# Routing of the first attention stage in groups of four batches, with the expert weights split in its first steps

## What was changed

The pipeline gets a period of four steps and two more kinds of pieces: "turns" pass the group and the position in it, "fours" run once in four steps for a group of four batches. Routing works on groups: logits of four batches stand side by side in one bank, and each VectorE instruction takes 32, 64 or 256 elements in place of 8, 16 or 64. TensorE's count for a group adds the earlier batches of the group with further matmuls. `sent` and `slot` hold all 32 batches, and no piece waits for a scatter; `sent` lies in the memory of `W1_hi`, which is written in the next stage. Scatters have lag 14 in place of 9, and GpSimd's steps are all written out. The experts' weights are loaded in steps 0 to 7, three 256 KB parts in each, and split with lag 2, in steps 2 to 9.

```diff
+TURN = 4
+TE = TURN * E0
...
-def pipeline(eng, pieces, n, lead):
-    def step(half, parity):
-        for lag, work in pieces:
-            h, p = half + (parity - lag) // 2, (parity - lag) % 2
-            if isinstance(half, int) and not 0 <= 2 * h + p < n:
+def pipeline(eng, pieces, n, lead, period=2):
+    def step(at, turn):
+        for lag, work, *kind in pieces:
+            q, i = at + (turn - lag) // period, (turn - lag) % period
+            if isinstance(at, int) and not 0 <= period * q + i < n:
                 continue
-            work(h, p)
+            if not kind:
+                work(q * (period // 2) + i // 2, i % 2)
+            elif kind[0] == "turns":
+                work(q, i)
+            elif i == period - 1:
+                work(q)
     for t in range(lead):
-        step(t // 2, t % 2)
-    with eng.Fori(lead // 2, n // 2) as half:
-        for parity in range(2):
-            step(half, parity)
-    for t in range(n, n + max(lag for lag, _ in pieces)):
-        step(t // 2, t % 2)
+        step(t // period, t % period)
+    if lead < n:
+        with eng.Fori(lead // period, n // period) as at:
+            for turn in range(period):
+                step(at, turn)
+    for t in range(n, n + max(piece[0] for piece in pieces)):
+        step(t // period, t % period)
...
-        xn1, xn1T, sent = sb("xn1", [P, 2, P]), sb("xn1T", [P, 2, P]), sb("sent", [P, 2, P])
+        xn1, xn1T = sb("xn1", [P, 2, P]), sb("xn1T", [P, 2, P])
+        sent = g.W1_hi[:, 0:2 * NB * P].bitcast(F32).rearrange("p (b d) -> p b d", d=P)
...
+        gt, eq, rank = sb("gt", [P, TE * E0]), sb("eq", [P, TE * E0]), sb("rank", [P, TE])
...
-                b = 2 * h + p
-                flat = g.w0[:, :, :].rearrange("p k f -> p (k f)")
-                for first, of in (SHIFT * SPLIT_PART, g.d_w_up0), ((SHIFT + UP_PARTS) * SPLIT_PART, g.d_w_down0):
-                    part = E0 * of.shape[2] // NB
-                    sp.dma_start(flat[:, ds(part * b + first, part)],
-                                 of.rearrange("p e f -> p (e f)")[:, ds(part * b, part)]).then_inc(g.weights0_in, 16)
+                b = 2 * h + p
+                if not isinstance(b, int) or b >= N_SPLIT // AT_ONCE:
+                    return
+                for k in range(AT_ONCE * b, AT_ONCE * b + AT_ONCE):
+                    of, k0 = (g.d_w_up0, 0) if k < UP_PARTS else (g.d_w_down0, UP_PARTS)
+                    sp.dma_start(g.w0[:, SHIFT + k, :], of.rearrange("p e f -> p (e f)")[:, SPLIT_PART * (k - k0):SPLIT_PART * (k - k0 + 1)]).then_inc(w0_in[b], 16)
             sp.dma_start(g.b_col, g.b_col0[:, :, :]).then_inc(b_col_out, 16)
-            pipeline(sp, [(0, load_ctx), (0, load_expert_weights)], NB, 2)
+            pipeline(sp, [(0, load_ctx), (0, load_expert_weights)], NB, 8)
...
-            def scatter(h, p):
-                b = 2 * h + p
+            def scatter(q, i):
+                b = TURN * q + i
                 wait_apart(g, pool, sent_ready, b + 1)
-                wait_apart(g, pool, routed, b + 1)
+                wait_apart(g, pool, routed, q + 1)
                 for c in range(2):
-                    nc.gpsimd.indirect_dma_start(g.xs[:, :], bass.IndirectOffsetOnAxis(slot[:, p, c:c + 1], 0),
-                                                 sent[:, p, :], None).then_inc(scattered[p], 16)
-            pipeline(pool, [(3, qk_affine), (2, qkv_scale), (6, x1_scale), (0, x_scale), (4, add_bo), (9, scatter)], NB, 12)
-            for p in range(2):
-                pool.wait_ge(scattered[p], 32 * (NB // 2))
+                    nc.gpsimd.indirect_dma_start(g.xs[:, :], bass.IndirectOffsetOnAxis(slot[:, b, c:c + 1], 0), sent[:, b, :], None).then_inc(scattered, 16)
+            pipeline(pool, [(3, qk_affine), (2, qkv_scale), (6, x1_scale), (0, x_scale), (4, add_bo), (14, scatter, "turns")], NB, NB, TURN)
+            pool.wait_ge(scattered, 32 * NB)
...
             def choose(part):
-                def work(h, p):
-                    b = 2 * h + p
-                    st = Steps(dve, rank_steps, 9, b, (0, 1, 2, 4, 5, 6, 7)[part])
+                def work(q):
+                    st = Steps(dve, rank_steps, 10, q, (0, 1, 2, 3, 5, 6, 7, 8)[part])
                     if part == 0:
-                        dve.wait_ge(lg_exp, b + 1)
+                        dve.wait_ge(lg_exp, q + 1)
                     else:
                         st.wait()
-                    gtv, eqv = (x[:, p, :].rearrange("p (e f) -> p e f", e=E0) for x in (gt, eq))
+                    gtv, eqv = (x[:, :].rearrange("p (b e f) -> p b e f", b=TURN, e=E0) for x in (gt, eq))
                     if part == 0:
-                        st(V.reciprocal(erec[:, p, :], esum[:, p, :]))
+                        st(V.tensor_reduce(esum[:, :], of(ex[:, :]), AX, ALU.add))
                     elif part == 1:
-                        st(V.tensor_scalar(pr[:, p, :], ex[:, p, :], erec[:, p, :], None, ALU.mult))
+                        st(V.reciprocal(erec[:, :], esum[:, :]))
                     elif part == 2:
-                        other, own = bcast(pr[:, p, :].unsqueeze(1), P, E0, E0), bcast(pr[:, p, :].unsqueeze(2), P, E0, E0)
+                        st(V.tensor_tensor(of(pr[:, :]), of(ex[:, :]), bcast(erec[:, :].unsqueeze(2), P, TURN, E0), ALU.mult))
+                    elif part == 3:
+                        other, own = bcast(of(pr[:, :]).unsqueeze(2), P, TURN, E0, E0), bcast(of(pr[:, :]).unsqueeze(3), P, TURN, E0, E0)
                         st(V.tensor_tensor(gtv, other, own, ALU.is_gt))
                         st(V.tensor_tensor(eqv, other, own, ALU.is_equal))
-                    elif part == 3:
-                        st(V.tensor_tensor(eq[:, p, :], eq[:, p, :], g.consts[:, C_LT:C_LT + E0 * E0], ALU.mult))
                     elif part == 4:
-                        st(V.tensor_tensor(gt[:, p, :], gt[:, p, :], eq[:, p, :], ALU.add))
+                        st(V.tensor_tensor(of(eq[:, :]), of(eq[:, :]), bcast(g.consts[:, C_LT:C_LT + E0 * E0].unsqueeze(1), P, TURN, E0 * E0), ALU.mult))
                     elif part == 5:
-                        st(V.tensor_reduce(rank[:, p, :], gtv, AX, ALU.add))
+                        st(V.tensor_tensor(gt[:, :], gt[:, :], eq[:, :], ALU.add))
+                    elif part == 6:
+                        st(V.tensor_reduce(rank[:, :], gt[:, :].rearrange("p (e f) -> p e f", f=E0), AX, ALU.add))
                     else:
-                        st(V.tensor_tensor(chosen[:, p, :].rearrange("p (c e) -> p c e", c=2), bcast(rank[:, p, :].unsqueeze(1), P, 2, E0),
-                                           g.consts[:, C_K:C_K + 2 * E0].rearrange("p (c e) -> p c e", c=2), ALU.is_equal))
-                        wait_free(dve, counted, b, 2)
-                        st(V.tensor_scalar(picked[:, p, :], rank[:, p, :], 1.5, None, ALU.is_lt))
+                        st(V.tensor_tensor(chosen[:, :].rearrange("p (b c e) -> p b c e", b=TURN, c=2), bcast(of(rank[:, :]).unsqueeze(2), P, TURN, 2, E0),
+                                           bcast(g.consts[:, C_K:C_K + 2 * E0].rearrange("p (c e) -> p c e", c=2).unsqueeze(1), P, TURN, 2, E0), ALU.is_equal))
+                        if not (isinstance(q, int) and q < 1):
+                            dve.wait_ge(counted, q)
+                        st(V.tensor_scalar(picked[:, :], rank[:, :], 1.5, None, ALU.is_lt))
                 return work
...
             def give_slots(part):
-                        dve.wait_ge(counted, b + 1)
-                        dve.wait_ge(rank_steps, 9 * b + 9)
-                        st(V.tensor_tensor(place[:, p, :], psR[:, 8:8 + E0], g.run[:, :], ALU.add))
+                        dve.wait_ge(counted, q + 1)
+                        dve.wait_ge(rank_steps, 10 * q + 10)
+                        st(V.tensor_tensor(of(place[:, :]), of(psR[:, TE:2 * TE]), bcast(g.run[:, :].unsqueeze(1), P, TURN, E0), ALU.add))
                         return
...
-                        if not (isinstance(b, int) and b < 2):
-                            dve.wait_ge(scattered[p], 32 * h)
-                        V.tensor_copy(g.slotf[:, ds(b, 1), :].rearrange("p a c -> p (a c)"), slotf[:, p, :])
-                        V.tensor_copy(slot[:, p, :], slotf[:, p, :]).then_inc(routed, 1)
+                        V.tensor_copy(slot[:, own, :].rearrange("p b c -> p (b c)"), g.slotf[:, own, :].rearrange("p b c -> p (b c)")).then_inc(routed, 1)
                 return work
...
-                if not isinstance(b, int) or b < NB - N_SPLIT // AT_ONCE:
+                if not isinstance(b, int) or b >= N_SPLIT // AT_ONCE:
                     return
-                for k in range(AT_ONCE * (b - NB) + N_SPLIT, AT_ONCE * (b + 1 - NB) + N_SPLIT):
+                for k in range(AT_ONCE * b, AT_ONCE * b + AT_ONCE):
...
+            fours = "fours"
```

(146 more changed lines are left out.)

## The program it belongs to

```python
x = x + xattn0(layernorm(x), ctx)            # 16 heads, q, k and v normalised
probs = softmax(layernorm(x) @ router_w.T)   # 8 experts
token_probs, idx = top_k(probs, 2)
for e in range(8):                           # out = w2 @ (gelu(wg @ x) * (w1 @ x))
    acc += expert_e(layernorm(x)) * gate_e   # gate_e: a token's probability for e, if chosen
x = x + acc                                  # then the second attention and 64 experts
```

## Baseline

| quantity | before |
|---|---|
| median of 3 runs | 1165.09 us (1162.02 to 1166.38) |
| profiled execution: time, span | 1166.14 us, 1164.0 us |
| VectorE busy in the span | 859.4 us (74%) |
| TensorE busy in the span | 939.7 us (81%) |
| ScalarE busy, GpSimd busy | 754.7 us (65%), 599.4 us (51%) |
| mean granted TensorE clock | 0.893 of full speed |

### One profiled run, no edit

The page is one execution under the profiler, slowest core; times in us unless marked ns, Lnnn a source line. Parts: engine busy times, 40 slices in busy tenths (PEclk is TensorE's granted clock), DMA queues, the critical chain, the costliest instruction groups (busy, mean ns, idle before and its releaser), DMA issues. The chain is left out here.

```text
span 1164.0 us, 29006 instructions
## 1 busy us (share of the span) xinstructions
PE 939.7 (81%) x8184; PEld 590.6 (51%) x8185; DVE 859.4 (74%) x2603; ACT 754.7 (65%) x1671; POOL 599.4 (51%) x701
## 2 busy tenths in 40 slices
PE   3787878787776238888887269999999999999998
PEld 1555556465554127777776144454545454545443
DVE  3799888888897656676667269787878787876754
ACT  2676666666666336566665137878787869787775
POOL 3456565656563212122121647777676767655554
PEclk9988787878786569999999569999999999999999
DMA  6111101111100022332333200001000000000000
GB/s 170 29 31 40 42 29 38 31 36 32 35 14 13 17 65 62 89 84 82 90 81 96 73 21 4 17 1 28 1 26 3 25 4 16 13 1 10 1 10 19
DMA packets 68970, 43.00 MB, mean 37 GB/s; under 512 B 13024, under 2 KB 66336, under 8 KB 68768
## 3 DMA queue, kind: packets, MB, share of 16 engines
q1 hardware_dynamic: 64800, 33.71, 10.5%
q0 software_dynamic: 4096, 8.40, 2.5%
HBM read 29.47 MB, written 12.62 MB: 36 GB/s over the span
## 5 line engine op out<-in xcount | busy, mean ns | idle before, releaser
L1111 POOL TENSOR_TENSOR hid_lo<-hid,hid_hi 128x512 f16<-128x512 f32 x192 | 238.3, 1245 | 146.6 <-ACT hid_hi L1449 143.5
L1273 DVE TENSOR_TENSOR hid<-psum,act_out 128x512 f32<-128x512 f32 x256 | 173.7, 685 | 104.4 <-ACT act_out L1442 36.9
L1442 ACT ACTIVATE act_out<-psum 128x512 f32<-128x512 f32 x256 | 152.5, 596 | 75.4 <-PE psum L1594 72.7
L1449 ACT ACTIVATE hid_hi<-hid 128x512 f16<-128x512 f32 x256 | 159.9, 625 | 16.6 <-DVE hid L1273 15.8
L888 POOL TENSOR_TENSOR hid_lo<-hid,hid_hi 128x512 f16<-128x512 f32 x40 | 46.3, 1158 | 173.0 <-ACT hid_hi L917 173.0
L859 PE MATMUL psum<-x_hi,w 128*128 128x256 f16 x320 | 88.2, 276 | 29.1 <-DVE x_lo L953 15.1
L1604 PE MATMUL psum<-CWT,sel 128*128 128x512 f16 x256 | 97.2, 380 | 1.8 <-DVE hid L1273 1.8
L1592 PE MATMUL psum<-XT_hi,W_hi 128*128 128x512 f16 x256 | 97.1, 379 | 0.0
L1612 PE MATMUL psum<-hid_hi,W_hi 128*128 128x512 f16 x256 | 97.0, 379 | 0.0
L1613 PE MATMUL psum<-hid_hi,W_lo 128*128 128x512 f16 x256 | 97.0, 379 | 0.0
L1614 PE MATMUL psum<-hid_lo,W_hi 128*128 128x512 f16 x256 | 97.0, 379 | 0.0
(11 more groups left out here) (244 smaller groups left out, 2430.0 us busy)
## 6 DMA issues: line engine op xcount, KB each, us to landing
xt<-xs SPq DMA_DIRECT2D x40, 128.0 KB, 2.2
ys<-yt SPq DMA_DIRECT2D x40, 128.0 KB, 2.8
stage<-in_w SPq DMA_DIRECT2D x40, 104.0 KB, 2.5
w<-in_w_up SPq DMA_DIRECT2D x32, 128.0 KB, 2.1
b_out<-in_b_down SPq DMA_DIRECT2D x40, 64.0 KB, 2.9
X<-in_x SPq DMA_DIRECT2D x4, 512.0 KB, 7.0
w<-in_w_down SPq DMA_DIRECT2D x32, 64.0 KB, 1.9
out_x<-res SPq DMA_DIRECT2D x8, 256.0 KB, 2.3
```

What stands on the lines that cost most here:

```text
L1111: G.tensor_tensor(hid_lo[:, f % BUF, :], hid[:, f % BUF, :], hid_hi[:, f % BUF, :], ALU.subtract).then_inc(low_pool_ready, 1)
L1273: V.tensor_tensor(hid[:, f % BUF, :], psW[gate_slot(i, f) % 2][:, :], act_out[:, f % 4, :], ALU.mult).then_inc(gate_used, 1)
L1442: A.activation(to, psU[f % 3][0:rows, :], ACT.Silu, scale=1 / (X_SCALE * W_SCALE)).then_inc(silu_ready, 1)
L1449: A.activation(hid_hi[:, f % BUF, :], hid[:, f % BUF, :], ACT.Copy).then_inc(high_ready, 1)
```

## Forecast, written ahead of the run

VectorE was taken to bound the first attention's loop, with TensorE next. 52 us (loop) + 14 (drain) - 3 (last scatters) - 5 (first steps) = 58 us saved, giving 1107 us, range 1090 to 1132 us.

## On the chip

The kernel now needs 1.7% less time.

The median is 1145.03 us (1143.15 to 1148.40, 4 runs) against 1164.66 us for the kernel before on the same chip: a ratio of 0.9834, with a 95% interval of 0.9810 to 0.9858. The change gains 20 us; the range began at 1090 and ended at 1132 us, with 1107 us as the likeliest. The profiled execution after has a span of 1143.5 us.

The account below looks back on a forecast made before the run.

Parts of the forecast that it names:

- The splits in the first steps: First attention's first steps: taking in the splits and 6.3 MB of weights costs 5 us more.
- The loop step: First attention's loop: a step falls from 11.4 to 9.3 us, 2.1 saved in about 25 steps, 52 us.
- 9.8 less 3.55 plus 1.2: VectorE's work in a loop step: with routing by four it needs 7.4 us.
- TensorE as the next bound: Loop step: after VectorE's 7.4 us, TensorE's 8.9 us of work, at granted clock 0.78, comes next.
- The drain: End of first attention: seven steps save 2 us each, 14 us; the last group's eight scatters cost 3 us more.
- The wait of up to 5 us for a scatter: Drain steps: ScalarE loses this wait, counted with the lost splits in 2 us saved from each of seven steps.

## Looking back

### Why the prediction was off

The direction was right, and 20 us came where 58 were forecast. Divided by stretch the forecast was, in about these sizes, 5 us saved in the first 12 steps (10 by routing, less 5 for splits and loads), 42 in the 20 loop steps and 11 in the drain. Measured were 17.5 us lost, 22.3 saved and 16.5 saved. Two causes of about 20 us each held the gain down, and each was tested: the splits cost 24 us in the first steps where 5 were allowed, and the old routing had filled only 2.3 us of VectorE's step, not the 3.55 that were subtracted.

**The splits in the first steps: forecast 5 us, measured 24.** The forecast reasoned that VectorE was busy only 28.6 of 40 us there, so the splits would mostly fit into idle time. But idle time in an engine whose work is a chain is a wait for another engine, and room only for work that fits into that wait. Here the splits filled none of it: from 20 us to the first loop residual VectorE was busy 17.5 us more than without them (88.7 for 71.2) and idle 7.5 us more as well (26.3 for 18.8). ScalarE's three splits (1.9 us a step) stood last in its step, in front of the copies of q and k. TensorE's scores waited 16.8 us in all for k's copy, for 4.3 without the splits, and VectorE's reciprocal 10.9 us for TensorE's products, for 5.0; VectorE's own splits came on top. With splits the steps came 12.0 us apart (VectorE's reciprocal from 48.3 to 120.5 us in six steps), with the splits put back to the drain 8.7 us (44.0 to 96.2): 3.3 us a step, more than either engine's own share (2.1 us on VectorE). Routing by four saved some 7 us in these steps (116.8 to 109.8 us with splits and loads as before), so 17.5 us were lost. With the splits put back alone the first loop residual came at 110.5 us in place of 134.3, and the kernel took 1133.9 us, 11 less than changed; in the drain they cost some 15 us (89.4 from the last loop residual to the next stage, for 74.1). With the loads put back as well it took 1133.6 us, so the 6.3 MB of early loads were not the cause. With the same splits moved to another place within their step, the residual came at 122.8 us: order alone was worth 11.5 us.

TensorE's clock is likely part of the rest. In the step after TensorE's wait of 2.47 us its granted clock was 0.50 (1.2 GHz) from 66 to 72 us, and eight products with the values took 0.65 us, for 0.40 at 2.4 GHz in a like step without splits; over the first steps the same work took 82.7 us in place of 72.6. With the splits moved it took 80.9 us, so the 11.5 us of order are hardly the clock's. How much of the other 13 us is, no run shows.

**The loop step: forecast 2.1 us, measured 1.17.** The mechanism held in the main: VectorE sets most of the loop step, and its busy time fell by 1.20 us a step (9.86 to 8.65), as the step did. The failed step of the sum is the subtraction "9.8 less 3.55 plus 1.2" (VectorE's work in a step, less the old routing, plus the new): the busy time of 9.8 us counts overlaps once, while 3.55 us is a sum of recorded durations that overlap. By distances between starts, added up over one step before and four steps after, the nineteen routing instructions of a batch fill about 2.3 us, and those of a group 5.0 us, 1.2 a batch: 1.1 us saved, as measured. The smallest instructions cost the least beside their recorded durations, and they are what the change saves. Eight more of them in each step, recorded at 0.16 us, started 0.07 us apart, and the kernel grew by 9.6 us where their durations would have made 41. Of the 0.56 us that they fill only 0.22 came out in the loop step, so VectorE does not set all of it.

The Trainium skill, "Perfetto Trace Analysis", section "DVE / Act Engine Instruction (TENSOR_ADD, Activation, etc)", says that the recorded window runs to the acknowledgement of the write, while the next instruction may begin to fetch once the one ahead has finished executing. The trace agrees: recorded 0.16 us, starts 0.07 apart.

**TensorE as the next bound** was named beside this. It is not shown: with half of each maximum left out the step fell on to 9.79 us. That kernel also shows that not all of VectorE's time counts, since its step lost 0.41 us for 0.52 us of busy time.

**The drain: forecast 14 less 3, measured 16.5.** Two errors cancel in part. To the tokens' final count the drain shrank by 28 us (from 78.0, between the last loop residual at 332.9 and the copy of the counts at 410.9, to 50.2), twice the forecast. But the next stage began 23.9 us after that copy, not 12.6: the slots of a group are known only once its fourth batch is routed, so 16 scatters were left on GpSimd and followed one another. First VectorE's copy of the last but one group's slots, then GpSimd's first two of the sixteen scatters and the last, in order of time (W_hi is the memory of the rows sent; the first had to wait for the slots):

```profile
373.13 0.19 DVE L492 CAST slot<-slot_in_xs 128x8 int32<-128x8 f32 x1
```

```profile
374.09 0.96 POOL L308 DMA_INDIRECT xs<-W_hi,slot  x1 [0.75 <-ACT W_hi L633]
375.36 0.96 POOL L308 DMA_INDIRECT xs<-W_hi,slot  x1 [0.31 <-issue]
...
393.56 0.96 POOL L308 DMA_INDIRECT xs<-W_hi,slot  x1 [0.30 <-issue]
```

They start about 1.27 us apart or more and last until 394.5 us, while the last zero rows were sent at 388.3 us. Each engine closes the stage with a DRAIN instruction. These are SyncE's (SP) and GpSimd's, after and then before; each line has the duration in ns three times and then the start.

```profile
L182 SPq DRAIN  x1: 7/7/7, 390.3 to 390.3; - x1
...
L182 POOLq DRAIN  x1: 5288/5288/5288, 396.0 to 396.0; - x1
```

```profile
L175 POOLq DRAIN  x1: 5292/5292/5292, 415.7 to 415.7; - x1
...
L175 SPq DRAIN  x1: 7/7/7, 422.6 to 422.6; - x1
```

After, all other engines were through at 390.3 us and GpSimd at 401.3: 11 us were lost where three had been allowed, 5.7 of them until the scatters had landed and 5.3 in GpSimd's DRAIN behind them. Before, that DRAIN ended at 421.0 us, ahead of SyncE's zero rows, and cost nothing. No run took the scatters away. The wait of up to 5 us for a scatter is gone with the own buffers, as forecast.

### What to carry to other kernels

Price small vector instructions by the distance between their starts, or by the difference of busy time; recorded durations overlap, and taking their sum from a busy time overstates a gain, here 3.55 us for 2.3. Before work is moved into a stretch with idle engines, find what the idle time waits for: if the new work stands ahead of what the chain needs next, its length is added whatever the busy share says. Work that is grouped to save instructions also arrives in groups, so look at what follows the last group, and at what had been hidden behind another engine until then.

### What the runs showed of the hardware

Two of the five instructions of 256 elements took twice as long in the loop. All three lines are of one moment of the kernel after, VectorE and GpSimd in order of time:

```profile
239.46 0.42 DVE L457 TENSOR_TENSOR gt<-pr 128x256 f32<-128x256 f32 x1
239.56 0.91 POOL L289 TENSOR_TENSOR qkn<-qkn,affine 128x256 f32<-128x256 f32 x1
239.80 0.95 DVE L458 TENSOR_TENSOR eq<-pr 128x256 f32<-128x256 f32 x1
```

The same line, and its neighbours, in the drain, where GpSimd has no such product to form:

```profile
357.21 0.42 DVE L457 TENSOR_TENSOR gt<-pr 128x256 f32<-128x256 f32 x1
357.54 0.42 DVE L458 TENSOR_TENSOR eq<-pr 128x256 f32<-128x256 f32 x1
357.88 0.28 DVE L408 BATCH_NORM_STATS2 st<-X 128x6 f32<-128x128 f32 x1
```

With GpSimd's instruction beside it, the comparison takes 0.95 us, and the next one starts 0.87 us after it (240.67 us) in place of 0.34; it looks like a wait for GpSimd's end at 240.47. In each of the five groups of the loop that meet it, this comparison and the sum of L462 end 0.28 or 0.29 us after GpSimd's product; where none ran, in the first group and in the drain, both took 0.42 us. For the two instructions that is some 0.9 us for each group of four batches, 0.2 us a step. No run took GpSimd's product away. The Trainium skill, "SBUF — State Buffer", section "Who interferes with whom", says that a VectorE instruction with two inputs in SBUF contends with a GpSimd instruction that reads SBUF, and that the later one waits for the other's end; these rows agree.
